# Chunked, interleaved ends of two attentions, and expert products issued ahead of the router's weights

**Profile.** How to read it: one execution, slowest core, us unless ns; L and a number is a source line. 1 busy time by engine, 2 the same in 40 slices (tenths; PEclk the granted TensorE clock), 3 DMA queues, 4 the chain that set the end, 5 groups by cost and what they waited for, 6 DMA issues and landing times.

```text
span 1854.7 us, 28301 instructions
## 1 busy us (share of the span) xinstructions
PE 1523.8 (82%) x8090; PEld 660.1 (36%) x8090; DVE 1259.6 (68%) x2836; ACT 916.6 (49%) x1791; POOL 435.8 (23%) x293
## 2 busy tenths in 40 slices
PE   6667666769999999997219644999999999869999
PEld 2222222413333333333218521233333333246665
DVE  8799998678888888861601145888888888134444
ACT  4733232417777777775003231477777777621111
POOL 6499897010001100001150250011010011100000
PEclk9888799859999999997559855799999999969999
DMA  2112122231111111200611143112111111000001
GB/s 74 37 68 80 68 80 81 56 93 33 54 40 39 52 39 39 52 14 2 187 51 52 44 75 84 40 40 53 40 39 51 39 39 39 1 18 18 17 17 31
DMA packets 67539, 91.66 MB, mean 49 GB/s; under 512 B 14041, under 2 KB 50081, under 8 KB 67457
## 3 DMA queue, kind: packets, MB, share of 16 engines
q1 hardware_dynamic: 65426, 86.66, 16.4%
q0 software_dynamic: 2048, 4.20, 1.2%
HBM read 74.50 MB, written 16.32 MB: 49 GB/s over the span
## 4 chain that ended last, share of the span: by engine, by line
PE 68%; DVE 20%; ACT 5%; POOL 3%; issue 2%; DMA 1%; SPq 1%; DVEq 0%; POOLq 0%; ACTq 0%
PE psum_a L1036 17%; PE psum_a L1018 15%; PE psum_b L1006 12%; DVE arena L631 6%; DVE arena L598 4%; PE psum_a L1748 3%; PE psum_b L1748 3%; PE psum_b L1757 2%; ACT psum_a L522 2%; PE psum_a L1757 2%; POOL expert_inputs L1510 2%; DVE extra L1306 2%; PE psum_a L1021 2%; PE psum_a L351 1%; DVE extra L1303 1%
## 5 line engine op out<-in xcount | busy, mean ns | idle before, releaser
L1184 ACT ACTIVATE arena<-psum_a 128x512 f32<-128x512 f32 (+3 forms) x1280 | 595.3, 537 | 207.4 <-PE psum_a L1018 102.4
L1306 DVE TENSOR_REDUCE extra<-psum_b 128x1 f32<-128x512 f32 x768 | 486.8, 684 | 71.6 <-PE psum_b L1006 69.8
L1006 PE MATMUL psum_b<-arena 72*128 72x512 bf16 (+3 forms) x1280 | 423.3, 368 | 33.3 <-DMA arena<-k_parts 31.6
L1018 PE MATMUL psum_a<-arena 75*128 75x512 bf16 (+3 forms) x1280 | 415.9, 353 | 3.7 <-ACT arena L1184 3.7
L1036 PE MATMUL psum_a<-arena,extra 128*32 128x512 f32 x2560 | 342.7, 607 | 1.8 <-ACT arena L1184 1.4
L1303 DVE CUSTOM_DVE_ANT_0 extra<-psum_b,mask_q 128x512 bf16<-128x512 f32 (+3 forms) x512 | 224.6, 487 | 74.0 <-PE psum_b L1006 60.9
L1018 PEld LDWEIGHTS psum_a<-arena 75*128 75x128 bf16 x1280 | 118.6, 98 | 351.0 <-ACT arena L1184 287.1
L336 POOL TENSOR_TENSOR arena<-arena,extra 128x1024 f32<-128x1024 f32 x48 | 170.7, 3569 | 41.1 <-DVE arena L631 28.9
L921 POOL TENSOR_TENSOR arena<-arena 128x512 f32<-128x512 f32 x64 | 81.6, 1276 | 415.0 <-ACT arena L1175 281.1
L1006 PEld LDWEIGHTS psum_b<-arena 72*128 72x128 bf16 x1280 | 118.9, 100 | 152.9 <-DMA arena<-k_parts 32.1
L1175 ACT ACTIVATE arena<-psum_a 128x512 f32<-128x512 f32 x128 | 76.4, 597 | 93.8 <-PE psum_a L1036 93.8
(11 more groups left out here) (306 smaller groups left out, 1700.9 us busy)
## 6 DMA issues: line engine op xcount, KB each, us to landing
arena<-q_parts SPq DMA_DIRECT2D x192, 96.0 KB
arena<-k_parts SPq DMA_DIRECT2D x192, 96.0 KB
extra<-c_rows SPq DMA_DIRECT2D x32, 512.0 KB, 3.5
arena<-in_L_ffn_fc_w_dram SPq DMA_DIRECT2D x32, 256.0 KB, 6.3
k_parts<-arena SPq DMA_DIRECT2D x40, 128.0 KB, 2.4
q_parts<-arena SPq DMA_DIRECT2D x24, 128.0 KB, 2.4
arena<-in_L_ffn_w_dram SPq DMA_DIRECT2D x24, 128.0 KB, 2.2
expert_inputs<-zeros SPq DMA_DIRECT2D x4, 512.0 KB, 6.0
```

The costliest lines, as they stand in the source:

```text
L1006: m = e.matmul(ps[:, at:at + width], s.mq[0:ROWS, b, i * P:(i + 1) * P], s.mk[0:ROWS, b, c * CW:c * CW + width], start=True, stop=True)
L1018: m = e.matmul(score_bank(p)[:, at:at + width], s.ek[0:ROWS + 3, b, j * P:(j + 1) * P], s.eq[0:ROWS + 3, b, (c + 1) * CW - width:(c + 1) * ...
L1184: m = e.activation(probabilities(s, b, kind, quad, k, width), score_bank(p)[:, at:at + width], ACT.Exp)
L1306: m = e.tensor_reduce(s.mpart[:, i, c:c + 1], ps[:, at:at + length], AX.X, ALU.max)
```

**Timings so far.**

| | us |
|---|---|
| median of 3 runs (1856.46 to 1858.47) | 1856.46 |
| profiled execution, its own time | 1856.66 |
| its span, first to last instruction | 1854.7 |
| mean granted clock of PE, share of full | 0.893 |
| busy: PE / DVE / ACT / POOL | 1523.8 / 1259.6 / 916.6 / 435.8 |

**Task.**

```python
x = x + L0_attn(layernorm(x))      # a selective-scan block ("mamba"), not touched here
x = x + L0_ffn(layernorm(x))       # attention 0, then 16 experts with capacity
x = x + L1_attn(layernorm(x))      # attention 1
x = x + L1_ffn(layernorm(x))       # 8 routed experts over all tokens, and a shared one

# inside L0_ffn: end of attention, norm, router
hidden = resid + (ctx @ o_w + o_b)
xt = layer_norm(hidden, ln2_w, ln2_b)
logits = xt @ router_w             # top 2, cumulative places per expert, capacity 256
xin = einsum('tec,td->ecd', dispatch, xt)
out = resid + combine(experts(xin))

# L1_attn ends in out @ Wo.T ; L1_ffn starts from its sum
x3 = x2 + ctx @ Wo.T
xf = layernorm(x3)
logits = xf @ router_w.T + experts_bias    # top 2, softmax over the two
moe = einsum('te,teh,ehd->td', cw, silu(xf @ w1) * (xf @ w3), w2)
```

**Change tried.** The two ends of attention and the routers' products become one interleaved sequence of four chunks, written once for both layers (`tail_pe`, `tail_act`, `tail_dve`). The scaling of the norm moves from DVE to ACT (`Identity` with a scale and a bias for each partition). DVE keeps the multiplication and addition of `ln2_w` and `ln2_b` in layer 0, one chunk late. The router's small weights are loaded when the last chunk of the context is turned, the experts' weights of layer 0 after the last chunk's sum. POOL's `x2` sum goes behind the 32 scatters. In layer 1, PE waits for `weights1_ready` only before the last product of gate_up(1), which writes the bank that held the logits.

```diff
+        TAIL = [("ctx", 0), ("ctx", 1), ("out", 0), ("ctx", 2), ("out", 1), ("ctx", 3), ("out", 2), ("out", 3), ("rows", 0), ("rows", 1),
+                ("logits", 0), ("rows", 2), ("logits", 1), ("rows", 3), ("logits", 2), ("logits", 3)]
+        def tail_pe(e, s, rows, rows_read, added, logits):
+            for what, c in TAIL:
+                tiles = [slice(t * P, (t + 1) * P) for t in range(4 * c, 4 * c + 4)]
+                if what == "ctx":
+                    for t in tiles:
+                        i = e.transpose(psum_a[:, t], s.ctx[:, t], ident[:, :])
+                elif what == "out":
+                    e.wait_ge(s.ctx_read, c + 1)
+                    for t in tiles:
+                        i = e.matmul(psum_b[:, t], s.ctxT[:, t], s.w[:, 3, :], start=True, stop=True)
+                elif what == "rows":
+                    e.wait_ge(chunk_normed, MAMBA_CHUNKS + NC * (2 * s.L + 1) + c + 1)
+                    for t in tiles:
+                        i = e.transpose(psum_a[:, t], rows[:, t], ident[:, :])
+                else:
+                    e.wait_ge(rows_read, c + 1)
+                    if c == 0:
+                        e.wait_ge(added, 2)
+                    logits(c)
+                    continue
+                i.then_inc(s.filled, 1)
+        def tail_act(e, s, x, rows, rowsT, rows_read, affine_ready, after_second=None):
+            for c in range(NC):
+                e.wait_ge(s.filled, tail_at(s, "ctx", c))
+                e.activation(s.ctxT[:, c * CW:(c + 1) * CW], psum_a[:, c * CW:(c + 1) * CW], ACT.Copy).then_inc(s.ctx_read, 1)
+            def scaled(c):
+                at = NC * (2 * s.L + 1) + c + 1
+                e.wait_ge(chunk_var, MAMBA_VARS + at)
+                e.activation(scale_of[:, 0, 4 * c:4 * c + 4], scale_of[:, 0, 4 * c:4 * c + 4], ACT.Sqrt).then_inc(chunk_std, 1)
+                e.wait_ge(chunk_scaled, at)
+                for t in range(4 * c, 4 * c + 4):
+                    i = e.activation(rows[:, t * D:(t + 1) * D], x[:, t * D:(t + 1) * D], ACT.Identity,
+                                     scale=scale_of[:, 0, t:t + 1], bias=shift_of[:, 0, t:t + 1])
+                i.then_inc(chunk_normed if affine_ready is None else affine_ready, 1)
+            def turned(c):
+                e.wait_ge(s.filled, tail_at(s, "rows", c))
+                e.activation(rowsT[:, c * CW:(c + 1) * CW], psum_a[:, c * CW:(c + 1) * CW], ACT.Copy).then_inc(rows_read, 1)
+                if c == 1 and after_second is not None:
+                    after_second()
+            lag = 0 if affine_ready is None else 1
+            for r in range(NC + lag):
+                if r < NC:
+                    scaled(r)
+                if r >= lag:
+                    turned(r - lag)
+        def tail_dve(e, s, x, residual, rows, added, affine_ready):
+            def affine(c):
+                chunk = tiled(rows)[:, 4 * c:4 * c + 4, :]
+                e.wait_ge(affine_ready, c + 1)
+                dve_link(e, e.tensor_tensor(chunk, chunk, ln2_w.unsqueeze(1).to_broadcast([P, 4, D]), ALU.mult))
+                e.tensor_tensor(chunk, chunk, ln2_b.unsqueeze(1).to_broadcast([P, 4, D]), ALU.add).then_inc(chunk_normed, 1)
+            for c in range(NC):
...
+                e.wait_ge(s.filled, tail_at(s, "out", c))
+                e.tensor_tensor(x[:, cols], psum_b[:, cols], residual[:, cols], ALU.add).then_inc(added, 1)
...
+                e.tensor_scalar(scale_of[:, 0, tiles], meanvar[:, tiles, 1], EPS, None, ALU.add).then_inc(chunk_var, 1)
+                e.wait_ge(chunk_std, MAMBA_VARS + at)
+                dve_link(e, e.reciprocal(scale_of[:, 0, tiles], scale_of[:, 0, tiles]))
+                e.scalar_tensor_tensor(shift_of[:, 0, tiles], meanvar[:, tiles, 0], -1.0, scale_of[:, 0, tiles], ALU.mult, ALU.mult).then_inc(chunk_scaled, 1)
+                if affine_ready is not None and c:
+                    affine(c - 1)
+            if affine_ready is not None:
+                affine(NC - 1)
@@ moe0_sync
-            e.wait_ge(hidden2_ready, 1)
+            e.wait_ge(att0.filled, tail_at(att0, "ctx", NC - 1))
...
+            e.wait_ge(hidden2_ready, NC)
             for x in range(E0):
@@ moe0_pool
-            e.wait_ge(hidden2_ready, 1)
-            e.tensor_tensor(x2, x1, hidden2, ALU.add).then_inc(x12_ready, 1)
-            e.wait_ge(x12_ready, 1)
+            e.wait_ge(hidden2_ready, NC)
...
+            e.tensor_tensor(x2, x1, hidden2, ALU.add).then_inc(x12_ready, 1)
+            e.wait_ge(x12_ready, 1)
             for b in range(2):
                 e.wait_ge(y_exp_stored[b], 16 * E0 // 2)
@@ moe1_sync
-            e.wait_ge(x3_ready, 1)
+            e.wait_ge(att1.filled, tail_at(att1, "ctx", NC - 1))
@@ moe1_pe, gate_up
                     if (m, k) == (0, 0) and not first:
                         e.wait_ge(unit_added, u - 1)
+                    elif (m, k) == (0, 0) and c == 1:
+                        e.wait_ge(weights1_ready, 1)
...
-            e.wait_ge(weights1_ready, 1)
             next_unit.pair = 0
```

More of the change, by code:

```diff
@@ L112, in program @@
         pool_step = sem("pool_step")
[L114 to L133, removed]
         counts = {"dve": 0, "act": 0, "pool": 0}
@@ L150, in pool_link @@
             e.wait_ge(pool_step, counts["pool"])
[L152 to L167, removed]
-                if affine is not None:
-                    chunk = tiled(dst)[:, 4 * c:4 * c + 4, :]
-                    for row, op in zip(affine, (ALU.mult, ALU.add)):
-                        dve_link(e, i)
-                        i = e.tensor_tensor(chunk, chunk, row.unsqueeze(1).to_broadcast([P, 4, D]), op)
-                i.then_inc(tile_normed, 1)
-            e.wait_ge(tile_normed, normed(name))
-        def norm_act(e, name):
-            e.wait_ge(var_ready, NORMS.index(name) + 1)
-            e.activation(spread[:, :], spread[:, :], ACT.Sqrt).then_inc(std_ready, 1)
         x_tok = slot(0)
@@ L829, in attention, with tail_at @@
             return s
+        TAIL = [("ctx", 0), ("ctx", 1), ("out", 0), ("ctx", 2), ("out", 1), ("ctx", 3), ("out", 2), ("out", 3), ("rows", 0), ("rows", 1),
+                ("logits", 0), ("rows", 2), ("logits", 1), ("rows", 3), ("logits", 2), ("logits", 3)]
+        def tail_at(s, what, c):
+            return len(s.order) + [x for x in TAIL if x[0] != "logits"].index((what, c)) + 1
+        def tail_pe(e, s, rows, rows_read, added, logits):
[19 more added lines that the diff above has]
+                i.then_inc(s.filled, 1)
@@ L1205, in att_act, with att_dve @@
             read_context("last", PAIRS - 1, 1, NC - 1)
-            e.wait_ge(s.filled, len(s.order) + 1)
-            e.activation(s.ctxT, psum_a[:, :], ACT.Copy).then_inc(s.ctx_read, 1)
-        def att_dve(e, s, finish):
+        def att_dve(e, s):
             def gated_out(c):
@@ L1798, in moe1_act, with router1 @@
         def moe1_act(e):
[L1799 to L1802 removed]
+            def router1():
+                e.wait_ge(router1_turned, 1)
+                e.activation(router1_w, psum_b[:, CW:CW + E1], ACT.Copy).then_inc(router1_read, 1)
+            tail_act(e, att1, x3, xf, xfT, xfT_read, None, router1)
             e.wait_ge(gap_ready, 1)
```

92 lines of the change are left out of this document (42 added, 50 removed).

**Effect.** The edit saved 1.1% of the run time.

The changed kernel runs in **1838.15 us** (median of 4 runs, 1837.93 to 1839.47), the kernel before beside it in 1856.89: 0.9893 of the time, 95% interval [0.9881, 0.9905]. That is 18.7 us less, where 16.9 were forecast, and 1.7 us from the predicted 1839.8.

A forecast was written before the change was run, and what follows sets the result against it. Over the span PE sets the end; at both ends of attention one engine works at a time, all on the path. 8.1 us (attention 0) plus 8.8 (attention 1), 16.9, off 1856.66 gave 1839.8 us, range 1836.0 to 1843.5.

The forecast's parts named there:

- DVE's rounds: End of attention 0: sum 0.73, statistics 1.52, square root and shift 0.61, affine step 1.50, together 4.36 us per chunk.
- ACT's rounds: End of attention 1: 4.13 us per chunk on ACT rules against DVE's 2.86, each waiting for PE's turns of its own chunk.
- End of attention 0: Layer 0, first turn of the context to last logit: 30.2 us instead of 38.25, 8.1 us earlier.
- PE's first five pieces: End of attention 0: eight turns, four output products, four turns, four products, four turns on PE, 7.02 us.
- The rival of a warm PE: Both tails: PE runs at full clock, so the logits get cheaper; 1835.3 to 1837.5 us, chance 0.12.
- End of attention 1: Layer 1, first turn of the context to last logit: about 28.5 us instead of 30.5, 2.0 us earlier.
- The two units: Layer 1: gate_up(0) and gate_up(1), 6.05 and 3.43 us, cover the weights' chain; down(0) 8.8 us sooner, 1 us to spare.
- Costed at nothing: End of attention 0: later small loads, expert-weight loads, POOL's x2 sum and iotas add no time to the path.
- The table load: Both tails: ACT stalls for about the load's length again, 1.28 us each, 2.6 in all; 1842.4 us, chance 0.05.
- the clock in layer 1's units: Layer 1's expert units: PE's full clock comes later, 45 us later giving 1862 us, slower than before; chance 0.01.
- its rival: Layer 1: PE still waits for the weights before gate_up(0), giving 2.0 instead of 8.8 us; 1846.6 us, chance 0.02.
- The third rival: End of attention 1: ACT's round takes 5.1 us, giving back 4 us; 1843.8 us, chance 0.07.

**Why the prediction was right.**

The mechanism was the one named, in both tails. The two places gave more than forecast (10.5 and 10.8 us for 8.1 and 8.8), because the stretches of PE, DVE's rounds and ACT's rounds were priced 4 to 17% high; the table load and gate_up(1) came as priced, gate_up(0) longer. That the total came within 1.7 us of 1839.8 is in part luck: in the profiled execution the untouched first 864 us took 4 us longer and hid part of the gain. On the two other chips the changed kernel took 1836.4 and 1836.5 us, near the lower end of the range, with 21.1 and 21.6 us gained for 16.9.

How far each part of the change carries is shown for the logits' interleaving (3.3 and 4.4 us), the wait (6.8 to 7.0) and the place of the x2 sum (3.0). The rest of tail 0, some 4 us (10.5 - 3.3 - 3.0, if these add up), is the work in chunks and the scaling on ACT, which no edit took apart.

**End of attention 0**, forecast 30.2 us to the last logit, measured 27.7 (892.51 + 3.43 - 868.22). Of the 2.4 us between,

- 1.0 is PE's first five pieces: 6.02 us (868.22 to 873.64 + 0.60) for the forecast 7.02. I had taken quarters of rows 2, but those rows lie around a gap of 1.97 us, and most of the 6.66 ran at half clock. Without the gap the second group of products takes 1.06 us. Busy time by stretch, after:

```profile
872.00:874.00 2.00, 2.00 (x17) 2.00 (x16) 1.72 (x7) 0.60 (x1) 0.00 (x0) 0.81 0.00 0
874.00:876.00 2.00, 2.00 (x19) 1.89 (x17) 0.39 (x5) 1.71 (x2) 0.00 (x0) 1.00 0.04 13
```

and before:

```profile
872.00:874.00 2.00, 2.00 (x11) 2.00 (x11) 0.00 (x0) 0.00 (x0) 0.00 (x0) 0.50 0.00 0
874.00:876.00 2.00, 2.00 (x12) 2.00 (x12) 0.00 (x0) 0.00 (x0) 0.00 (x0) 0.54 0.00 0
```

  The clock stands at 1.00 where the kernel before still had 0.54. That the closed gap is the reason is read from these rows and was not tried alone. The rival of a warm PE was thus right for this piece, if the gap is the reason, and wrong for the logits, on which it put its price.
- 0.7 is DVE's rounds: 12.37 us (876.72 to 889.09, from the first sum to the end of the last affine step of the three) for the forecast 13.08, a round of 4.10 instead of 4.36. The affine pair costs 1.32 us from its start to the next instruction's where I priced 1.50, square root and shift 0.53 where I priced 0.61. The lengths, added, count twice the 0.08 us by which neighbours on DVE overlap in the rows (880.21 + 0.69 against the next start at 880.82).
- 0.7 is PE's end, 6.85 for 7.5: PE's groups likewise overlap by about 0.2 us each in the rows.

**End of attention 1**, forecast 28.5 us, measured 26.3: 8.09 for 8.97 us to the first square root (the same 0.9 in PE's pieces), rounds of 11.57 for 12.59 (the first of 3.53, since the first turns still ran at full clock), 6.66 for 6.96 behind the last square root. ACT, not DVE, sets these rounds, as forecast; the edit that lets ACT run ahead brought them to DVE's 2.77.

**The two units.** gate_up(0) starts at the last logit's end, as forecast. It took 6.44 us to the next unit where I priced 6.05:

```profile
1645.00:1647.00 2.00, 2.00 (x4) 0.74 (x3) 1.51 (x8) 0.54 (x2) 0.00 (x0) 0.50 0.00 0
1647.00:1649.00 2.00, 2.00 (x6) 0.87 (x5) 1.39 (x6) 1.65 (x2) 0.00 (x0) 0.86 0.00 0
```

PE still stands at 0.50 up to 1647, 5.3 us in, later than I priced. The cover held: the weights are ready at 1648.62, before the last quarter of gate_up(1), ACT's Silu runs 1648.31 to 1649.33, the product ends at 1650.65, and PE never waits until down(0) at 1651.54. Forecast from context 1 to down(0): 38.05, measured 36.05.

**Costed at nothing.** The loads of the experts' weights start at 885.62 and keep the bus busy (332 GB/s at 907 to 909) until just before 913, the first scatter comes at 914.35: the cover was there, but less than 2 us of it. POOL's sum of x2 runs from 954.77 to 959.29, 85 us ahead of the gathers. From the logits to the first scatter it is 18.3 us, as before. But "at nothing" was only half of the answer for x2: I asked what its move could cost and not what its staying would have cost, which is 3.0 us.

**The other rivals.** The table load did not stall ACT a second time (876.19 follows 876.17), the rounds did not grow, PE did not wait for the weights, and the clock in layer 1's units did not fall behind (185.96 us to the end in both). The wait for the weights, put back by an edit, cost 6.8 us in the profile, which is the 8.8 - 2.0 of its rival; doing without the table load gave 1.2 and 1.4 us, about its row's length.

**Two slips of the working.** The third rival prices a round of 5.1 us at 4 us in all; over the three rounds of the sum it is 2.9 (3 x 0.97). And the forecast's chance and the rivals' already add up to 1.00, so the further 0.02 is one too many. Neither touches the sum.

**What to carry to other kernels.**

When a serial end is cut into chunks, price the path piece by piece, but read the rows' starts and not only their lengths, and ask of each gap that closes what the clock behind it will be. Of what is moved out of the way, ask also what it would collide with if it stayed: on this chip a long elementwise operation of GpSimd can hold even a four-column operation of VectorE until its own end. And of two chains that meet, the shorter one's late hand-over becomes the next wait as soon as the other is sped up: here a copy of 0.16 us, made one round late, held PE's logits for 2.00 us.

**What the runs showed of the hardware that was not expected.**

- Beside a 4.50-us sum on POOL, a 0.17-us TENSOR_SCALAR of DVE took 3.25 us; beside steps of 1.26 us, 1.09, and a SCALAR_TENSOR_TENSOR 0.85 instead of 0.16. The statistics ahead of them (0.87 for four, and 0.38) were not slowed.
- A table load of 1.28 us cost 1.2 us in one tail and 1.4 in the other, and no second stall.
- Through 7 us of logits without a pause (32 passes of 8 or 16 columns) the granted clock stood at 0.50, in both layers of the run with the logits last; the output products of attention 0's end in the changed kernel ran at 1.00 from 874 us on.
- The same 864 us of one kernel varied by 4 us between executions, with the granted clock at 0.89 or 1.00 between 30 and 60 us. A single profile of before and after showed 17.2 us less where the two changed places had given 21.3.
